# Mixer on one core: rows of B for the product states come through DRAM, and state 14's scan input moves from VectorE's product to TensorE's diagonal blocks

## The chip, the cores and the metric

The kernel runs on one core of one Trainium2 chip, as one launch. The time is the device time of the whole launch in microseconds; the runs shown are repeated executions of the same program, and their median counts. PE is TensorE, ACT is ScalarE, DVE is VectorE, POOL is GpSimd, SP is SyncE (here it only issues transfers).

## The reference

Two sublayers follow each other, on 8 sequences of 1024 rows of 128 values, all in float32. The change lies in the first, a state-space mixer (16 states, 256 inner channels):

```python
xz = layernorm(x) @ W_in.T                      # 128 -> 2 x 256: xc and z
xc = silu(conv_over_4_rows(xc) + conv_b)
dBC = xc @ W_x.T                                # delta (64), Bm (16), Cm (16)
delta = softplus(delta @ W_dt.T + b_dt)
deltaA = exp(delta[..., None] * A)              # A = -exp(A_log), 256 x 16
BX = delta[..., None] * Bm[:, :, None, :] * xc[..., None]
hs = scan of  h = deltaA * h_before + BX        # along the rows, for each channel and state
y = einsum('bldn,bln->bld', hs, Cm) + Dp * xc
x = x + layernorm((y * silu(z)) @ W_out.T)
```

The second is attention over groups of 8 rows and a mixture of 8 experts with one expert per row, each with a norm and a residual. The change doesn't touch its code.

## The kernel before, in words

**Stages.** The mixer runs first (its scans start between 30.8 and 806.4 us), then attention and the routing of rows to experts, then the experts with scatters of the finished rows. The mixer works in 16 steps `g`, each a half sequence of 512 rows (`HALF`), and a step in 16 states `n`. Channels lie on the 128 partitions, in two blocks `c`; the 512 rows lie along the free axis. Every engine has a program of its own (`step(g)` in each engine's block), written by hand in the order of the states; semaphores join them.

**One state.** ACT makes the decay block `abuf` (`decay`, L778, ring of 4). The scan's input BX, two blocks of 128 x 512, must lie in PSUM, in `ps_bx` (two bank pairs; even states use the first pair, `bx_even`). DVE scans both blocks (`scan`, L982) into `hbuf`, a ring of 4 (`RING`). POOL multiplies the two scanned blocks by row n of C, spread over the partitions (`product`, L1169), into `cm`, a ring of 8, and PE sums `cm` over the states in PSUM (`sum_state`, L534). DVE's scan of state n waits until POOL's product of state n - 4 is done, as they share `hbuf`.

**Three ways to make BX** from u = delta * xc (`u`, in SBUF) and B:

- odd states: ACT scales the turned u by a column of B (`scaled`, L789), PE turns it back (L514);
- even states not in `PRODUCT`, which are 2, 6 and 10 (`DIAGONAL`): POOL makes diagonal blocks of B (`diagonal`, L1155, 128 x 512), PE multiplies the turned u by them (`state_in`, L511, eight matmuls a state);
- the states of `PRODUCT`, 0, 4, 8, 12 and 14: PE spreads row n of B over the partitions with four matmuls into the second bank of `bx_even` (L496), and DVE multiplies u by it (`input_product`, L993, one instruction of 1024 elements a partition) into both banks of `bx_even`.

```python
mm = pe.matmul(ps_bx[1][:, j * P:(j + 1) * P],                                     # L496
               bT[:, parity(g), j, n:n + 1].broadcast_to([P, P]), ident[:, :], is_transpose=True, ...)
dve.tensor_tensor(bx_even[:, :, :], u[parity(g)][:, :, :],                         # L993
                  bx_even[:, 1:2, :].broadcast_to([P, CH, HALF]), ALU.mult)
```

In DVE's program `input_product(g, n)` stands behind `scan(g, n - 1)` and ahead of `scan(g, n)`. Before the scan of the state that lies two before a product state, the two channel blocks are scanned in reversed order (L977), so that the bank that PE spreads into comes free first.

**The rows of C.** `dbc` holds delta's projection, then 16 rows of B, then 16 of C. SP stores C's rows to a DRAM tensor (`store_c`, L306, in state 7 of the step before) and loads each, spread over all partitions, 256 KB, into `crep`, a ring of 4 (`load_c`, L316). `load_c(g, n)` waits until POOL's product of state n - 4 is done. SP's queue holds in the same order the loads of x for the step after next, the stores of finished rows and the loads of the residual.

**Else on these engines in a step.** DVE: the gate (L1002, state 3) and delta (L962, state 8). POOL: u (`f_u`, L1140, state 8), the normed input (`normed`, L1146, state 4), the residual sum (`add_residual`, L1182, state 15) and, in the first 8 steps, saving end states (`save`, L1173). In the last stage, which the change leaves alone but whose rows are read below: DVE's L2334 (4 elements, both inputs in SBUF) and L2375 (a sum of two SBUF tiles of 512 elements), POOL's L2416 (a product of two SBUF tiles of 512 elements) and L2403 (a scatter, whose offsets it reads from SBUF). In attention: POOL's L2030 (scalings of 128 elements) and DVE's L1832 (a product of two SBUF tiles of 32 elements). L1022 is a DVE scaling of 4 elements in the mixer's last step; L968 is the first step's u, made by DVE.

Of the kernel before, what the change touches and what calls it, by code (L numbers as in the profile page):

```python
# [19 lines left out]
ALU = mybir.AluOpType  # L20
ACT = mybir.ActivationFunctionType
AX = mybir.AxisListType
F32 = mybir.dt.float32
# [36 lines left out]
def mamba(nc, sem, carrier, banks, pairs, sel, ident, half_neg, x, xt, w_in_t, conv_rows, per_channel, w_x_t, w_dt_t, w_out_t, x1, c_rows, rs, late_loads, s_late,  # L60
# [8 lines left out]
    with ctx:  # L69
# [44 lines left out]
        hstate = sb("hstate", [P, 2 * SEQS * NST * CH])  # L114
        abuf = sb("abuf", [P, RING, CH, HALF])
# [41 lines left out]
        s_crows = sem("c_rows_stored")  # L157
# [12 lines left out]
        s_brep = sem("b_spread")  # L170
# [49 lines left out]
        PRODUCT = (0, 4, 8, 12, 14)  # L220
# [33 lines left out]
        def _(sp_):  # L254
# [45 lines left out]
            def store_c(f):  # L300
                sp_.wait_ge(s_split, f + 1)
                sp_.sem_inc(carrier, 1)
                if past(f, 2):
                    sp_.wait_ge(s_cm, (f - 1) * NST)
                    sp_.sem_inc(carrier, 1)
                sp_.dma_start(c_rows[parity(f)], dbc[BROW + NST:P, :]).then_inc(s_crows, 16)  # L306

            def load_c(g, n):
                k = g * NST + n
                if n == 0:  # L310
                    sp_.wait_ge(s_crows, 16 * (g + 1))
                    sp_.sem_inc(carrier, 1)
                if past(k, RING):
                    sp_.wait_ge(s_cm, k - RING + 1)
                    sp_.sem_inc(carrier, 1)
                sp_.dma_start(crep[:, n % RING, :], c_rows[parity(g), n, :].partition_broadcast(P))\  # L316
                   .then_inc(s_crep[n % RING], 16)
# [26 lines left out]
            def step(g):  # L344
                for n in range(NST):
                    load_c(g, n)
# [56 lines left out]
        def _(pe):  # L403
# [81 lines left out]
            def state_in(g, n):  # L485

                k = g * NST + n
                if n == 0:
                    pe.wait_ge(s_bt, g + 1)
                if isinstance(g, int) and (g, n) == (0, 1):  # L490
                    pe.wait_ge(s_rst, 1)
                if n in PRODUCT:
                    if past(k, 2):
                        pe.wait_ge(s_scan, 2 * (k - 2) + 1)
                    for j in range(TT):
                        mm = pe.matmul(ps_bx[1][:, j * P:(j + 1) * P],  # L496
                                       bT[:, parity(g), j, n:n + 1].broadcast_to([P, P]), ident[:, :], is_transpose=True,
                                       start=True, stop=True)
                    mm.then_inc(s_brep, 1)
                    return  # L500
# [157 lines left out]
            state_in(0, 0)  # L658
# [23 lines left out]
        def _(act):  # L682
# [63 lines left out]
            def f_bT(f):  # L746
                act.wait_ge(s_bt_mm, f + 1)
                if past(f, 2):
                    act.wait_ge(s_diag, (f - 1) * len(DIAGONAL))
                    act.wait_ge(s_ub, (f - 1) * (NST // 2))  # L750
                    act.wait_ge(s_brep, (f - 1) * len(PRODUCT))
# [170 lines left out]
        def _(dve):  # L922
# [47 lines left out]
            def scan(g, n):  # L970
# [6 lines left out]
                for c in (range(CH), reversed(range(CH)))[(n + 2) % NST in PRODUCT]:  # L977
# [8 lines left out]
            def input_product(g, n):  # L986
# [3 lines left out]
                dve.wait_ge(s_brep, g * len(PRODUCT) + PRODUCT.index(n) + 1)  # L990
                if past(g, 1) or n >= 4:
                    dve.wait_ge(s_scan, 2 * (g * NST + n - 2) + 2)
                dve.tensor_tensor(bx_even[:, :, :], u[parity(g)][:, :, :], bx_even[:, 1:2, :].broadcast_to([P, CH, HALF]),  # L993
                                  ALU.mult).then_inc(s_bu, 1)
# [1437 lines left out]
def build(nc, x, xt, w_in_t, conv_rows, per_channel, w_x_t, w_dt_t, w_out_t, wqkv_t, bqk, wo_t, wo_rows, wg_t, rows, biases, norm1, w1, w2,  # L2432
          consts, ids, out):
    x1 = nc.dram_tensor("x1_rows", [SEQS * LENGTH, D], F32, kind="Internal").ap()
    c_rows = nc.dram_tensor("c_rows", [2, NST, HALF], F32, kind="Internal").ap()
# [3 lines left out]
    with ExitStack() as ctx:  # L2439
# [46 lines left out]
        mamba(nc, sem, carrier, banks, pairs, sel, ident, half_neg, x, xt, w_in_t, conv_rows, per_channel, w_x_t, w_dt_t, w_out_t, x1, c_rows, rs, late, s_late,  # L2486
# [103 lines left out]
```

## Time and profile before

| | us |
|---|---|
| median of 3 runs (1162.7 to 1164.03) | 1162.83 |
| the profiled execution: its own time | 1161.04 |
| its span, first to last instruction | 1159.2 |
| busy in the span: PE / DVE / ACT / POOL | 1051.4 / 1044.4 / 973.2 / 932.5 |

The page gives shares of the whole span, which mix the mixer with two later stages. The mixer's steps repeat every 47.8 us, so a stretch of that length, wherever it begins, shows one step. In the views below an instruction that waits for a semaphore shows as idle time of its engine with a releaser behind "<-"; one that was issued and then held shows as a longer duration.

### The profile page before, as it was taken

Reading aid. Unit: us, or ns where it says so; the run is one execution under the profiler, and the core shown is the slowest. Engines: PE = TensorE matmul, PEld = TensorE weight load, DVE = VectorE, ACT = ScalarE, POOL = GpSimd, SP = SyncE. Lnnn points to the kernel's source line nnn. Section 1 sums busy time; section 2 is a strip of 40 time slices with the busy share of each in tenths; the row PEclk is TensorE's granted clock in tenths of the full one; section 3 lists DMA queues with packets and bytes.
Section 4 is the critical chain, followed back from the end, with each engine's and each line's share of the span. In section 5 each row is a group of like instructions: output and inputs, shape, how many; then the busy total and the mean of one; then the engine's idle time right before and its main releaser. Section 6 shows DMA issues by size and latency. Waiting matters only on the chain. (4 is left out here: it accounts for less than half of the span.)

```text
span 1159.2 us, 25745 instructions
## 1 busy us (share of the span) xinstructions
PE 1051.4 (91%) x8362; PEld 882.6 (76%) x8362; DVE 1044.4 (90%) x1993; ACT 973.2 (84%) x2044; POOL 932.5 (80%) x710
## 2 busy tenths in 40 slices
PE   7699999899999999999999999988888887899991
PEld 3488887788878888788788887867566656889991
DVE  6999999899999999999999999998579987688884
ACT  3989999999999999999999999987478885566672
POOL 2499999899999999999899998988437875586655
PEclk9899999999999999999999999989999999999996
DMA  7633333343333433334333333442476656877650
GB/s 201 195 110 120 99 120 99 107 128 93 120 96 120 125 101 120 104 108 123 106 117 114 97 108 99 111 142 71 125 174 152 174 147 179 258 247 246 222 197 27
DMA packets 151746, 156.57 MB, mean 135 GB/s; under 512 B 47136, under 2 KB 97058, under 8 KB 151614
## 3 DMA queue, kind: packets, MB, share of 16 engines
q1 hardware_dynamic: 146270, 142.31, 41.6%
q0 software_dynamic: 5344, 12.63, 3.2%
q8 instruction: 68, 1.11, 0.4%
q14 instruction: 64, 0.52, 0.2%
HBM read 111.42 MB, written 23.20 MB: 116 GB/s over the span
## 5 line engine op out<-in xcount | busy, mean ns | idle before, releaser
L1169 POOL TENSOR_TENSOR cm<-rows_or_blocks 128x1024 f32<-128x1024 f32 x256 | 604.2, 2371 | 75.7 <-DVE rows_or_blocks L982 74.0
L982 DVE TENSOR_TENSOR_SCAN rows_or_blocks<-abuf,hstate,bank_pair 128x512 f32<-128x512 f32 x512 | 612.0, 1260 | 15.8 <-PE bank_pair L511 6.6
L534 PE MATMUL bank_pair<-ident,cm 128*128 128x128 f32 x2048 | 252.6, 273 | 1.3 <-POOL cm L1169 1.3
L534 PEld LDWEIGHTS bank_pair<-ident,cm 128*128 128x128 f32 x2048 | 229.6, 140 | 10.7 <-issue 8.5
L778 ACT ACTIVATE abuf<-delta,aneg 128x512 f32<-128x512 f32 x256 | 166.4, 713 | 4.3 <-DVE rows_or_blocks L982 4.2
L778 ACT ACTIVATE abuf<-xg_or_delta,aneg 128x512 f32<-128x512 f32 x256 | 166.7, 714 | 3.9 <-DVE rows_or_blocks L982 3.0
L514 PE MATMUL bank_pair<-ident,ub 128*128 128x128 f32 x1024 | 136.3, 276 | 10.9 <-ACT ub L789 6.8
L514 PEld LDWEIGHTS bank_pair<-ident,ub 128*128 128x128 f32 x1024 | 117.9, 142 | 29.5 <-issue 19.4
L429 PE MATMUL bank_pair<-xnT,rows_or_blocks 128*128 128x512 f32 x256 | 124.5, 602 | 4.1 <-DVE xnT L955 2.1
L789 ACT ACTIVATE ub<-vs_or_uT,bT 128x256 f32<-128x256 f32 x256 | 108.7, 498 | 0.2
L789 ACT ACTIVATE ub<-uT,bT 128x256 f32<-128x256 f32 x256 | 108.6, 497 | 0.1
L2403 POOL DMA_INDIRECT out<-res,tokens x71 | 71.4, 1005 | 44.5 <-DVE res L2375 28.6
L2065 POOL DMA_INDIRECT routed<-pk,desti x64 | 63.7, 995 | 26.2 <-issue 13.5
L2227 PE MATMUL bank_pair<-d_yT,w_of_tile 128*128 128x128 f32 x568 | 75.4, 276 | 4.7 <-issue 4.7
L2251 PE MATMUL bank_pair<-w,hT 128*128 x568 | 78.5, 281 | 0.0
L2227 PEld LDWEIGHTS bank_pair<-d_yT,w_of_tile 128*128 128x128 f32 x568 | 69.2, 192 | 5.5 <-issue 5.5
L2278 ACT ACTIVATE hT<-bank_pair 128x512 f32<-128x512 f32 x71 | 42.3, 595 | 33.4 <-PE bank_pair L2227 32.6
L2251 PEld LDWEIGHTS bank_pair<-w,hT 128*128 128x128 f32 x568 | 69.1, 192 | 0.8
L429 PEld LDWEIGHTS bank_pair<-xnT,rows_or_blocks 128*128 128x128 f32 x256 | 43.6, 193 | 32.0 <-issue 29.5
L496 PEld LDWEIGHTS bank_pair<-ident,bT 128*128 128x128 f32 x320 | 38.6, 137 | 33.6 <-issue 29.7
L511 PEld LDWEIGHTS bank_pair<-bdiag,uT 128*128 128x128 f32 x384 | 48.6, 197 | 13.2 <-issue 11.2
L511 PEld LDWEIGHTS bank_pair<-bdiag,vs_or_uT 128*128 128x128 f32 x384 | 48.0, 195 | 13.3 <-issue 11.4
(297 smaller groups left out, 1930.6 us busy)
## 6 DMA issues: line engine op xcount, KB each, us to landing
rows_or_blocks<-c_rows SPq DMA_DIRECT2D x256, 256.0 KB, 3.2
w_of_tile<-w SPq DMA_DIRECT2D x71, 256.0 KB
rows_or_blocks<-routed SPq DMA_DIRECT2D x71, 128.5 KB
xT_and_rstd<-in_xt SPq DMA_DIRECT2D x16, 257.5 KB, 3.6
xres<-in_x SPq DMA_DIRECT2D x16, 256.0 KB, 4.1
x_rows<-x1t SPq DMA_DIRECT2D x16, 256.0 KB, 3.6
xg_or_delta<-x_rows SPq DMA_DIRECT2D x16, 256.0 KB, 3.3
v_rows<-vs_or_uT SPq DMA_DIRECT2D x16, 256.0 KB, 2.5
```

The lines of the kernel that those rows point to most:

```text
L429: mm = pe.matmul(bank_xc(f, c)[:, :], w_tap[:, k, c * P:(c + 1) * P], xnT[:, parity(f), k:k + HALF], start=k == 0, stop=k == TAPS - 1)
L511: mm = pe.matmul(dst, uT[parity(g)][:, j, c * P:(c + 1) * P], bdiag[:, ring_of(g, n), j, :], start=True, stop=True)
L514: mm = pe.transpose(dst, ub[:, n // 2 % 2, j, c * P:(c + 1) * P], ident[:, :])
L534: mm = pe.matmul(ps_y[j // 2][:, (j % 2 * CH + c) * P:(j % 2 * CH + c + 1) * P], cm[:, n % CM_RING, c, j * P:(j + 1) * P], ident[:, :], is ...
L778: e = act.activation(abuf[:, n % RING, c, :], delta[parity(g)][:, c, :], ACT.Exp, scale=aneg[:, c, n:n + 1])
L789: i = act.activation(ub[:, n // 2 % 2, j, :], uT[parity(g)][:, j, :], ACT.Copy, scale=bT[:, parity(g), j, n:n + 1])
L982: dve.tensor_tensor_scan(hbuf[:, n % RING, c, :], abuf[:, n % RING, c, :], ps_bx[n % 2 * CH + c][:, :], hstate[:, bass.ds(g * (NST * CH) + ...
L1169: pool.tensor_tensor(cm[:, n % CM_RING, :, :], hbuf[:, n % RING, :, :], c, ALU.mult).then_inc(s_cm, 1)
L2065: pool.indirect_dma_start(out=routed[:, :], out_offset=bass.IndirectOffsetOnAxis(ap=desti[:, j % DEEP, i:i + 1], axis=0), in_=pk[:, j % DE ...
L2227: mm = pe.matmul(ps_h[t % 2][:, k * P:(k + 1) * P], w1[:, t % W1_RING, k * P:(k + 1) * P], yT[:, t % YT_RING, :], start=True, stop=True)
L2251: mm = pe.matmul(dst, hT[:, t % 2, k, :], w["w2"][:, bass.ds(e[t], 1), k, :].rearrange("p o d -> p (o d)"), start=False, stop=k == DF // P ...
L2403: pool.indirect_dma_start(out=out[:, :], out_offset=bass.IndirectOffsetOnAxis(ap=tokens[:, q % 2, i:i + 1], axis=0), in_=res[:, q % 2, i, ...
```

## The change

State 14 leaves `PRODUCT` and so becomes a fourth `DIAGONAL` state. For the four product states that are left, PE's spread is gone: SP stores B's rows beside C's and loads the row, spread over the partitions, into a new SBUF tile `brep`, a ring of 2 (`load_b`, ahead of `load_c` of the same state). DVE's product then reads u and that tile, and still writes both banks of `bx_even`. The reversed order of the two scans goes, and the waits for PE's spread with it.

```diff
@@ -112,6 +112,7 @@
         ub = sb("ub", [P, 2, TT, DI])
         hstate = sb("hstate", [P, 2 * SEQS * NST * CH])
+        brep = sb("b_spread", [P, 2, HALF])
         abuf = sb("abuf", [P, RING, CH, HALF])
         at = 2 * 4 * ROW
         hbuf = arena[:, at:at + RING * CH * HALF].rearrange("p (r c l) -> p r c l", r=RING, c=CH)
...
@@ -154,7 +155,7 @@
         s_xd = sem("skip_scaled")
         s_dbc = sem("dbc_projected")
         s_split = sem("dbc_copied")
-        s_crows = sem("c_rows_stored")
+        s_crows = sem("b_and_c_rows_stored")
         s_crep = [sem(f"c_loaded{i}") for i in range(RING)]
         s_bt_mm = sem("b_turned")
         s_bt = sem("b_turned_copied")
...
@@ -167,7 +168,7 @@
         s_diag = sem("b_diagonal")
         s_ub = sem("u_scaled_by_b")
         s_bx = sem("bx_ready")
-        s_brep = sem("b_spread")
+        s_brep = [sem(f"b_loaded{i}") for i in range(2)]
         s_bu = sem("u_times_b")
         s_a = sem("decay_ready")
         s_scan = sem("scan_done")
...
@@ -217,7 +218,7 @@
             return not isinstance(g, int) or 0 <= g < STEPS
-        PRODUCT = (0, 4, 8, 12, 14)
+        PRODUCT = (0, 4, 8, 12)
         DIAGONAL = tuple(n for n in range(0, NST, 2) if n not in PRODUCT)
         PE_MADE = CH * (NST - len(PRODUCT))
...
@@ -303,7 +304,17 @@
                 if past(f, 2):
                     sp_.wait_ge(s_cm, (f - 1) * NST)
                     sp_.sem_inc(carrier, 1)
-                sp_.dma_start(c_rows[parity(f)], dbc[BROW + NST:P, :]).then_inc(s_crows, 16)
+                sp_.dma_start(bc_rows[parity(f)], dbc[BROW:P, :]).then_inc(s_crows, 16)
+
+            def load_b(g, n):
+                k = g * len(PRODUCT) + PRODUCT.index(n)
+                if n == PRODUCT[0]:
+                    sp_.wait_ge(s_crows, 16 * (g + 1))
+                    sp_.sem_inc(carrier, 1)
+                if k >= 2:
+                    sp_.wait_ge(s_bu, k - 1)
+                    sp_.sem_inc(carrier, 1)
+                sp_.dma_start(brep[:, k % 2, :], bc_rows[parity(g), n, :].partition_broadcast(P)).then_inc(s_brep[k % 2], 16)
             def load_c(g, n):
                 k = g * NST + n
...
@@ -313,7 +324,7 @@
                 if past(k, RING):
                     sp_.wait_ge(s_cm, k - RING + 1)
                     sp_.sem_inc(carrier, 1)
-                sp_.dma_start(crep[:, n % RING, :], c_rows[parity(g), n, :].partition_broadcast(P))\
+                sp_.dma_start(crep[:, n % RING, :], bc_rows[parity(g), NST + n, :].partition_broadcast(P))\
                    .then_inc(s_crep[n % RING], 16)
             def clear_kz(j):
...
@@ -343,6 +354,8 @@
             def step(g):
                 for n in range(NST):
+                    if n in PRODUCT:
+                        load_b(g, n)
                     load_c(g, n)
                     if isinstance(g, int) and g == STEPS - 1:
                         ahead(n)
...
@@ -485,19 +498,10 @@
             def state_in(g, n):
                 k = g * NST + n
-                if n == 0:
-                    pe.wait_ge(s_bt, g + 1)
-                if isinstance(g, int) and (g, n) == (0, 1):
+                if n in PRODUCT:
+                    return
+                if (g, n) == (0, 1):
                     pe.wait_ge(s_rst, 1)
-                if n in PRODUCT:
-                    if past(k, 2):
-                        pe.wait_ge(s_scan, 2 * (k - 2) + 1)
-                    for j in range(TT):
-                        mm = pe.matmul(ps_bx[1][:, j * P:(j + 1) * P],
-                                       bT[:, parity(g), j, n:n + 1].broadcast_to([P, P]), ident[:, :], is_transpose=True,
-                                       start=True, stop=True)
-                    mm.then_inc(s_brep, 1)
-                    return
                 if n in DIAGONAL:
                     pe.wait_ge(s_diag, g * len(DIAGONAL) + DIAGONAL.index(n) + 1)
                 else:
...
@@ -655,7 +659,6 @@
             turn_b(0)
             f_dt(0, 0)
             f_dt(0, 1)
-            state_in(0, 0)
             f_xc(1, 0, range(TAPS))
             f_xc(1, 1, (0, 1))
             turn_rstd(0)
...
@@ -748,7 +751,6 @@
                 if past(f, 2):
                     act.wait_ge(s_diag, (f - 1) * len(DIAGONAL))
                     act.wait_ge(s_ub, (f - 1) * (NST // 2))
-                    act.wait_ge(s_brep, (f - 1) * len(PRODUCT))
                 act.activation(bT[:, parity(f), :, :],
                                m0[:, :].rearrange("p (t r) -> p t r", t=TT)[:, :, BROW:BROW + NST],
                                ACT.Copy).then_inc(s_bt, 1)
...
@@ -974,7 +976,7 @@
                     dve.wait_ge(s_cm, k - RING + 1)
                     if n % 2 == 0 and k - RING < SEQS * NST:
                         dve.wait_ge(s_save, g * (NST // 2) + (n - RING) // 2 + 1)
-                for c in (range(CH), reversed(range(CH)))[(n + 2) % NST in PRODUCT]:
+                for c in range(CH):
                     if n in PRODUCT:
                         dve.wait_ge(s_bu, g * len(PRODUCT) + PRODUCT.index(n) + 1)
                     else:
...
@@ -987,11 +989,12 @@
                 if n == 0:
                     dve.wait_ge(s_u, g + 1)
-                dve.wait_ge(s_brep, g * len(PRODUCT) + PRODUCT.index(n) + 1)
+                k = g * len(PRODUCT) + PRODUCT.index(n)
+                dve.wait_ge(s_brep[k % 2], 16 * (k // 2 + 1))
                 if past(g, 1) or n >= 4:
                     dve.wait_ge(s_scan, 2 * (g * NST + n - 2) + 2)
-                dve.tensor_tensor(bx_even[:, :, :], u[parity(g)][:, :, :], bx_even[:, 1:2, :].broadcast_to([P, CH, HALF]),
-                                  ALU.mult).then_inc(s_bu, 1)
+                dve.tensor_tensor(bx_even[:, :, :], u[parity(g)][:, :, :],
+                                  brep[:, k % 2, :].unsqueeze(1).broadcast_to([P, CH, HALF]), ALU.mult).then_inc(s_bu, 1)
             def gate(t):
...
@@ -2432,7 +2435,7 @@
 def build(nc, x, xt, w_in_t, conv_rows, per_channel, w_x_t, w_dt_t, w_out_t, wqkv_t, bqk, wo_t, wo_rows, wg_t, rows, biases, norm1, w1, w2,
           consts, ids, out):
     x1 = nc.dram_tensor("x1_rows", [SEQS * LENGTH, D], F32, kind="Internal").ap()
-    c_rows = nc.dram_tensor("c_rows", [2, NST, HALF], F32, kind="Internal").ap()
+    bc_rows = nc.dram_tensor("bc_rows", [2, 2 * NST, HALF], F32, kind="Internal").ap()
     rs = nc.dram_tensor("rstd_rows", [STEPS, TAPS - 1 + HALF], F32, kind="Internal").ap()
     v_rows = nc.dram_tensor("v_rows", [2, GT * P, D], F32, kind="Internal").ap()
     routed = nc.dram_tensor("routed", [EXPERTS * CAP + P, ROW], F32, kind="Internal").ap()
```

## Rows read from the trace of the kernel before

**Rows 1.** Busy time of each engine: two steps, start-up, last full step.

```profile
core 0: us, PE busy (x) PEld busy (x) DVE busy (x) ACT busy (x) POOL busy (x), PEclk, DMA share, GB/s
...
273.50:321.30 47.80, 46.51 (x340) 39.40 (x338) 46.28 (x40) 46.05 (x93) 45.16 (x32) 1.00 0.37 112
...
560.30:608.10 47.80, 46.50 (x338) 39.27 (x337) 46.29 (x40) 46.12 (x94) 44.25 (x23) 1.00 0.37 113
...
23.00:63.70 40.70, 31.15 (x158) 22.50 (x157) 35.77 (x100) 33.04 (x60) 22.24 (x19) 0.87 0.60 190
...
732.90:780.70 47.80, 40.12 (x288) 35.87 (x287) 46.35 (x58) 43.52 (x91) 42.59 (x23) 0.89 0.42 128
```

**Rows 2.** Line L962 (delta), odd steps: durations, first and last start.

```profile
L962 DVE SCALAR_TENSOR_TENSOR delta<-xT_or_softplus,bank_pair x8: 1207/1210/1217, 63.7 to 732.9; 128x1024 f32<-128x1024 f32 x8
```

**Rows 3.** Order of time, DVE, one step: start, us, instructions, idle before.

```profile
464.06 1.23 DVE L993 TENSOR_TENSOR bank_pair<-xn_or_u,bank_pair 128x1024 f32<-128x1024 f32 x1 [0.40 <-PE bank_pair L496]
465.43 4.79 DVE L982 TENSOR_TENSOR_SCAN rows_or_blocks<-abuf,hstate,bank_pair 128x512 f32<-128x512 f32 x4
...
493.54 1.20 DVE L993 TENSOR_TENSOR bank_pair<-u,bank_pair 128x1024 f32<-128x1024 f32 x1
```

**Rows 4.** Groups by line, whole span: count, busy us, mean ns, idle.

```profile
L993 DVE TENSOR_TENSOR bank_pair<-u,bank_pair 128x1024 f32<-128x1024 f32 x40 | 48.5, 1213 | 5.7 <-PE bank_pair L496 5.7
...
L511 PE MATMUL bank_pair<-bdiag,uT 128*128 128x128 f32 x384 | 51.7, 287 | 5.1 <-DVE rows_or_blocks L982 5.0
...
L496 PE MATMUL bank_pair<-ident,bT 128*128 128x128 f32 x320 | 48.0, 273 | 1.6 <-DVE rows_or_blocks L982 1.6
...
L1155 POOL TENSOR_SCALAR_AFFINE_SELECT bdiag<-bT 128x512 f32<-128x512 f32 x48 | 30.5, 635 | 17.2 <-ACT bT L752 17.2
...
L968 DVE TENSOR_TENSOR xn_or_u<-xg_or_delta,qT_or_xc 128x1024 f32<-128x1024 f32 x1 | 1.2, 1226 | 0.0
```

**Rows 5.** Lines L982 and L1169: durations, min/median/max ns.

```profile
L982 DVE TENSOR_TENSOR_SCAN rows_or_blocks<-abuf,hstate,bank_pair x512: 1247/1256/1282, 30.8 to 806.4; 128x512 f32<-128x512 f32 x171
...
L1169 POOL TENSOR_TENSOR cm<-rows_or_blocks x256: 2343/2368/2429, 33.4 to 808.9; 128x1024 f32<-128x1024 f32 x128
```

**Rows 6.** C's loads (L316), 200 to 800 us: issue ns, landing.

```profile
L316 SPq DMA_DIRECT2D rows_or_blocks<-c_rows x200: 319/320/343, 199.9 to 797.5; - x100
...
DMA to landing us min/median/max: 3.0/3.2/5.7
```

**Rows 7.** Order of time, POOL, the same step as rows 3.

```profile
482.96 2.37 POOL L1169 TENSOR_TENSOR cm<-rows_or_blocks 128x1024 f32<-128x1024 f32 x1 [1.29 <-DVE rows_or_blocks L982]
```

**Rows 8.** Line L2334, DVE, last stage: durations, min/median/max ns.

```profile
L2334 DVE SCALAR_TENSOR_TENSOR d_shift_b<-d_mv_b,d_rstd_b x18: 128/1126/1454, 1007.2 to 1144.6; 128x4 f32<-128x4 f32 x18
```

**Rows 9.** Order of time: one L2334 on DVE and POOL's product.

```profile
1116.44 1.45 DVE L2334 SCALAR_TENSOR_TENSOR d_shift_b<-d_mv_b,d_rstd_b 128x4 f32<-128x4 f32 x1
...
1116.67 1.20 POOL L2416 TENSOR_TENSOR rows_scaled<-rows_or_blocks,row_params 128x512 f32<-128x512 f32 x1
```

**Rows 10.** Order of time: DVE's L1022 and POOL's product, scan stage.

```profile
759.36 2.37 POOL L1169 TENSOR_TENSOR cm<-rows_or_blocks 128x1024 f32<-128x1024 f32 x1
...
760.61 1.15 DVE L1022 TENSOR_SCALAR b_vare<-b_mv 128x4 f32<-128x4 f32 x1
```

**Rows 11.** Line L2403, POOL, last stage: durations, min/median/max ns.

```profile
L2403 POOL DMA_INDIRECT out<-res,tokens x71: 964/973/1672, 1013.1 to 1151.1; - x71
```

**Rows 12.** Order of time: DVE's sum L2375 and POOL's L2403.

```profile
1040.43 0.69 DVE L2375 TENSOR_TENSOR res<-z_out,rows_or_blocks 128x512 f32<-128x512 f32 x1
1040.53 1.42 POOL L2403 DMA_INDIRECT out<-res,tokens  x1 [0.30 <-issue]
```

**Rows 13.** Order of time: POOL's scalings L2030, DVE's L1832.

```profile
862.52 1.77 POOL L2030 TENSOR_SCALAR xn_or_u<-xg_or_delta,b_rstd,b_shift 128x128 f32<-128x128 f32 x4 [0.34 <-DVE b_shift L1737]
862.64 0.19 DVE L1832 TENSOR_TENSOR eqr<-eq,table 128x32 f32<-128x32 f32 x1
```

More of the change, by code:

```diff
@@ L57, in group_rows, with mamba @@
     return [v[j // (GROUPS // 2), j % (GROUPS // 2)] for j in range(GROUPS)]
-def mamba(nc, sem, carrier, banks, pairs, sel, ident, half_neg, x, xt, w_in_t, conv_rows, per_channel, w_x_t, w_dt_t, w_out_t, x1, c_rows, rs, late_loads, s_late,
+def mamba(nc, sem, carrier, banks, pairs, sel, ident, half_neg, x, xt, w_in_t, conv_rows, per_channel, w_x_t, w_dt_t, w_out_t, x1, bc_rows, rs, late_loads, s_late,
           biases, bias_parts, biases_in, bias_chain, w, arena, front, S, v_rows):
@@ L2485, in build @@
         S = {n: sem("B_" + n) for n in names.split()}
-        mamba(nc, sem, carrier, banks, pairs, sel, ident, half_neg, x, xt, w_in_t, conv_rows, per_channel, w_x_t, w_dt_t, w_out_t, x1, c_rows, rs, late, s_late,
+        mamba(nc, sem, carrier, banks, pairs, sel, ident, half_neg, x, xt, w_in_t, conv_rows, per_channel, w_x_t, w_dt_t, w_out_t, x1, bc_rows, rs, late, s_late,
               w["biases"], w["bias_parts"], biases, bias_chain, w, arena, front, S, v_rows)
```

## The prediction

> **What bounds the kernel now.** The change lies in the scan stage, which is 16 steps of 16 states, so I first read the busy time of each engine step by step [rows 1]. A step is 47.8 us long: the first and the last delta product of one buffer stand (732.9 - 63.7) / 14 apart [rows 2]. In a step without start-up or tail all four compute engines are busy for nearly all of it: PE 46.5, DVE 46.3, ACT 46.1, POOL 45.2 us in the first half of the steps (where POOL also saves states) and 44.3 in the second [rows 1]. So no engine has more than 3.5 us of a step to give, and whatever is added to one of them beyond its own idle time lengthens the step.
>
> Then the order of time on DVE [rows 3]: scans follow each other without gaps, and five times a step a product of u and B stands between them; the one for state 14 (464.06) had to wait 0.40 us for PE's spread of B. Last the groups by line [rows 4] for prices, and the spread of the durations [rows 5]: scans take 1247 to 1282 ns and POOL's products 2343 to 2429 ns, so today DVE and POOL run beside each other undisturbed. Every DVE instruction of the scan stage has at most one full tile from SBUF; its other one comes from PSUM.
>
> **The change part by part.**
>
> *State 14's product goes.* DVE loses 16 instructions of 1.21 us [rows 4], with the 0.40 us wait in front and some 0.14 us until the next scan (1.23 us from 464.06, next scan at 465.43 [rows 3]): DVE's step falls by 1.21 + 0.40 + 0.14 = 1.75, to 46.05 us.
>
> *PE.* Five spreads of four go (20 matmuls), eight diagonal matmuls come. By the groups [rows 4] a spread is 48.0 / 320 = 0.15 us of busy time, a diagonal one 51.7 / 384 = 0.135: PE's step falls by 3.0 - 1.1 = 1.9, to 44.6 us. No end moves.
>
> *POOL* makes one more diagonal block a step, 0.635 us [rows 4]. Its step becomes 45.16 + 0.64 = 45.8 in the first half and 44.25 + 0.64 = 44.9 in the second. ACT makes nothing more or less: 46.05 us, so even without any new cost the step can't fall below about 46.1 us.
>
> *B through DRAM.* The store grows from 16 rows to 32, four loads of 256 KB a step are added on SP's queue, each issued in 0.32 us and landing after 3.0 to 5.7 us in this stage [rows 6]. The load of B for state n is issued when POOL's product of state n - 5 is done, because the load of C before it in SP's program waits for that. POOL's product of state 3 ran from 482.96 to 485.33 [rows 7], and DVE's product of state 8 began at 493.54 [rows 3]: 8.2 us of lead against 0.32 + 0.32 + 5.7 at the most, so the load is hidden. Behind the waits stand only the C loads, which had their own wait for the same count. If POOL fell back by the whole ring of four, the lead would be one state's scan pair, 2 x 1.2 us, and DVE would wait some 1.5 us a product; that is the cover and the price without it.
>
> *Both inputs of the product in SBUF.* This is the step that I think decides. Until now the product read u from SBUF and B from PSUM; after it both come from SBUF. The instruction itself costs the same: the one product of this shape with both inputs in SBUF, at the start where POOL did nothing, took 1.226 us [rows 4]. But beside a working POOL such instructions are held. In the last stage a DVE instruction of 4 elements with two SBUF inputs takes 128 ns at best, 1126 at the median and 1454 at most [rows 8]; in the case shown [rows 9] it started at 1116.44 and ended at 1117.89, and POOL's product of two SBUF tiles ended at 1117.87. In the scan stage itself a DVE scaling of 4 elements (one SBUF input, so not quite the case here) took 1.15 us and ended at 761.76, where POOL's product ended at 759.36 + 2.37 = 761.73 [rows 10]. The reverse is there too: a POOL instruction that takes 973 ns at the median took 1.42 us where it started inside a DVE sum with two SBUF inputs (1040.43 to 1041.12), and ended 0.83 us behind that sum [rows 11, 12]. One pair speaks against it: a 0.19 us DVE product of two SBUF tiles of 32 elements ran at its normal time while POOL ran scalings [rows 13].
>
> No row shows a long DVE instruction against a long POOL one, so I bound it. A product held on POOL's account costs DVE between 0 and 2.37 us; POOL, held on DVE's, between 0 and 1.21 us. For the forecast I take POOL's loss at the full 1.21 us, as [rows 12] is the nearest case (a POOL instruction that starts inside a DVE one waits to its end), and DVE's at the middle, 1.2 us, as [rows 9, 10] show waits to the end of whatever is running. POOL's step is then 45.8 + 4 x 1.21 = 50.6 us in the first half and 44.9 + 4.84 = 49.7 in the second; DVE's is 46.05 + 4 x 1.2 = 50.9. The two agree, and they must nearly: where POOL falls back, the ring of four blocks holds DVE until POOL is the pace, and where POOL is ahead, DVE's waits are short.
>
> The Trainium skill ("SBUF — State Buffer", section "Who interferes with whom") states the rule behind this: a Vector instruction with two SBUF inputs and a GpSimd instruction that reads SBUF exclude each other for the whole instruction, whoever starts first. By that rule the sum is the one made here, as [rows 9, 12] say; by [rows 13] alone it would be that of the first rival.
>
> *Sum.* From 63.7 to 732.9 us lie 14 steps, some 7.5 with saves and 6.5 without: 7.5 x (50.6 - 47.8) + 6.5 x (49.7 - 47.8) = 21 + 12 = 33 us. In the start-up (23 to 63.7) POOL is busy for 22.2 of 40.7 us [rows 1], so two products there cost nothing. In the last steps POOL has 5.2 us idle of 47.8 [rows 1], and DVE, with 46.35 busy, pays its waits less the product saved: 0 to 6, I take 3. Together +36 us. The profiled execution took 1161.04 us for a span of 1159.2; its span would become 1195 and its time 1197. The median of the runs shown, 1162.83, lies 1.8 above it: **1199 us**.
>
> **The rivals.**
>
> *No exclusion at this size (faster).* If only tiny instructions are held, or the product slips in as in [rows 13], the change is what it looks like: DVE's step 46.05, ACT's 46.05, so about 46.3 with the remaining small waits, 1.5 us less. 15 steps give -22: 1141 us (1136 to 1147). For it: [rows 13], and that today's scans and POOL's products run undisturbed [rows 5]. Against it: [rows 8 to 12]. It decides where POOL loses less than about 0.6 us a product, as its step, 45.4 on the mean of both halves, then stays under 47.8. Chance 0.12.
>
> *Only DVE waits.* If the DVE product waits for POOL but never holds POOL, POOL's step stays 45.8, it keeps up, and the waits stay short, about 0.5 us a product: 46.05 + 2 = 48.0, no gain and no loss, about 1162 us (1156 to 1168). For it: nothing shows a POOL product of the scan's length held. Against it: [rows 11, 12]. Chance 0.06.
>
> *DVE waits longer still.* Whole POOL products at each hold (2.37 us), or B's load late because the ring is full (1.5 us): 46.05 + 4 x 2.37 = 55.5, +7.7 us a step, some 1270 us. Against it: a held instruction got in at the end of the very instruction that it met [rows 9, 10], and a POOL that is itself held can't also run through. Chance 0.05.
>
> **How the numbers follow.** The forecast has 0.77. Its own range is 1182 to 1224: eight holds a step (four on either side), each 0.15 us shorter or longer, move it by 1.2 us, and 14 steps by 17. Between it and the second rival lies all that a partial hold would give, so the range reaches down to 1165 and up to 1224; outside lie the first rival, the third, and a rest, together about 0.2. A measurement of this kernel can tell about 0.2% (2.3 us) from no change. Faster is the first rival and a part of the second: 0.14. Within 0.2%: 0.04. Slower: 0.82.
>
> **What would show it.** In the changed profile: the mean of the product's line well over 1.21 us (2 to 2.5), with a wide spread; POOL's products no longer within 2343 to 2429 ns, some over 3 us; each held one ending where the other engine's instruction ends; a step of 50 to 51 us in the first half and about 1 us less in the second; PE and ACT with 4 to 6 us idle in it; no wait of DVE for the B transfers. Wrong, if the product's line stays at 1.21 to 1.23 us with POOL's spread as before: then the step must be near 46.3. If POOL's spread stays and only the DVE product is longer, it is the second rival. If DVE's idle time in front of the product is put down to the transfers, the lead was too short.

## The result and the profile after

The changed kernel takes 1216.42 us (median of 8 runs, 1212.37 to 1219.04) against 1163.17 us for the kernel before in the same session (8 runs): ratio 1.0456, 95% interval 1.0437 to 1.0476, or +53 us. The profiled execution took 1212.81 us, its span is 1211.1 us. All of the loss lies in the scan stage: from the end of POOL's last product with C to the end of the span it is 347.9 us before (811.3 to 1159.2) and 348.2 us after (862.9 to 1211.1), and only the steps are longer.

The line of delta, which gave the step before [rows 2], gives it again: (782.3 - 65.8) / 14 = 51.2 us, 3.4 us more. 15 such steps make 51 us.

```profile
L964 DVE SCALAR_TENSOR_TENSOR delta<-xT_or_softplus,bank_pair x8: 1206/1207/1209, 65.8 to 782.3; 128x1024 f32<-128x1024 f32 x8
```

Busy time by stretch in the changed kernel, which answers to [rows 1]: first a step of the first half and one of the second, then four stretches that follow each other inside a step.

```profile
core 0: us, PE busy (x) PEld busy (x) DVE busy (x) ACT busy (x) POOL busy (x), PEclk, DMA share, GB/s
321.80:373.00 51.20, 47.47 (x334) 40.51 (x333) 49.19 (x39) 46.19 (x93) 49.44 (x32) 0.97 0.40 126
577.80:629.00 51.20, 47.74 (x335) 40.64 (x334) 48.12 (x39) 46.27 (x94) 48.46 (x24) 0.97 0.42 128
...
374.00:376.50 2.50, 0.00 (x0) 0.00 (x0) 2.50 (x4) 2.50 (x6) 2.50 (x3) 1.00 0.37 127
376.50:377.30 0.80, 0.70 (x6) 0.73 (x7) 0.80 (x1) 0.74 (x2) 0.80 (x1) 0.96 0.00 0
377.30:380.70 3.40, 3.40 (x18) 3.40 (x18) 3.40 (x4) 2.93 (x6) 3.40 (x2) 0.51 0.49 161
380.70:384.00 3.30, 3.30 (x32) 3.30 (x31) 3.03 (x4) 2.83 (x5) 3.30 (x4) 1.00 0.21 79
```

Two things stand there. DVE is busy for 2 to 3 us and POOL for 4 us more of a step than before, though DVE has a product less. And PE, which the forecast left alone, stands still for 2.5 us, starts, and then runs at 0.51 of its clock (1.2 GHz instead of 2.4) for 3.4 us: 18 matmuls there, 32 in the 3.3 us after it. The kernel before had a granted clock of 1.00 in the two steps of [rows 1] from 273.50 and 560.30 us. In the changed kernel 13 of the 14 steps from 66 to 783 us have 0.97, as the two above.

The groups by line of the changed kernel (busy us and mean ns after the bar, then idle time before them and what ended it), against [rows 4]:

```profile
L996 DVE TENSOR_TENSOR bank_pair<-xn_or_u,b_spread 128x1024 f32<-128x1024 f32 x32 | 66.0, 2061 | 0.0
L996 DVE TENSOR_TENSOR bank_pair<-u,b_spread 128x1024 f32<-128x1024 f32 x32 | 64.6, 2018 | 0.0
...
L1172 POOL TENSOR_TENSOR cm<-rows_or_blocks 128x1024 f32<-128x1024 f32 x256 | 662.6, 2599 | 58.6 <-DVE rows_or_blocks L984 58.1
...
L515 PE MATMUL bank_pair<-bdiag,vs_or_uT 128*128 128x128 f32 x512 | 73.0, 300 | 22.6 <-DVE rows_or_blocks L984 22.6
L515 PE MATMUL bank_pair<-bdiag,uT 128*128 128x128 f32 x512 | 72.9, 300 | 18.9 <-DVE rows_or_blocks L984 18.9
```

DVE's product (L996) takes 2.04 us on the mean instead of 1.21: its 64 instructions cost 130.6 us, where 80 cost 97 before. The durations of single instructions (min/median/max), against [rows 5]:

```profile
L996 DVE TENSOR_TENSOR bank_pair<-u,b_spread x32: 1202/2162/2872, 88.9 to 846.8; 128x1024 f32<-128x1024 f32 x32
...
L1172 POOL TENSOR_TENSOR cm<-rows_or_blocks x256: 2345/2373/3381, 34.1 to 860.5; 128x1024 f32<-128x1024 f32 x128
```

Most of POOL's products keep their 2.37 us; some take up to 3.38. Who holds whom is in the order of time (start, us, and in brackets the idle time before): the product of state 8 on DVE, POOL beside it, one product of state 4, and PE at the next step's state 8.

```profile
320.04 2.87 DVE L996 TENSOR_TENSOR bank_pair<-u,b_spread 128x1024 f32<-128x1024 f32 x1
322.82 1.21 DVE L964 SCALAR_TENSOR_TENSOR xg_or_delta<-xT_or_softplus,bank_pair 128x1024 f32<-128x1024 f32 x1
...
360.52 1.21 DVE L996 TENSOR_TENSOR bank_pair<-xn_or_u,b_spread 128x1024 f32<-128x1024 f32 x1
...
319.44 2.37 POOL L1172 TENSOR_TENSOR cm<-rows_or_blocks 128x1024 f32<-128x1024 f32 x1
...
321.78 3.33 POOL L1172 TENSOR_TENSOR cm<-rows_or_blocks 128x1024 f32<-128x1024 f32 x1
...
372.09 1.91 PE L538 MATMUL bank_pair<-ident,cm 128*128 128x128 f32 x16
376.60 3.16 PE L515 MATMUL bank_pair<-bdiag,vs_or_uT 128*128 128x128 f32 x16 [2.60 <-DVE rows_or_blocks L984]
```

DVE issues at 320.04 and gets in where POOL's product ends, 319.44 + 2.37 = 321.81; it ends 1.10 us later, at 322.91. POOL's next product, issued at 321.78, is held meanwhile and takes 3.33. So here DVE pays 2.87 - 1.21 = 1.66 us and POOL 3.33 - 2.37 = 0.96. The product of state 4 (360.52) meets no running product of POOL and keeps its 1.21 us. Delta (L964) and the scan of state 8 stand behind that product on DVE, and PE's blocks for state 10 (L515) need the bank pair that this scan reads: 2.60 us of idle PE. The waits of the steps say the same (us in total, times, longest); first the kernel before, 100 to 700 us:

```profile
PE bank_pair L511 <- DVE rows_or_blocks L982: 7.0, 13, 1.0
```

and the changed one, 100 to 770 us, PE's row and DVE's:

```profile
PE bank_pair L515 <- DVE rows_or_blocks L984: 32.1, 13, 2.6
...
DVE rows_or_blocks L984 <- PE bank_pair L518: 13.7, 25, 1.5
DVE ygT L1005 <- PE bank_pair L538: 10.4, 13, 1.0
```

PE loses time at state 10, then works without a gap, and from state 11 to the gate DVE waits for it. The loads of B land in time (landing after 3.1 to 5.3 us, against [rows 6]), and no row has DVE waiting for them:

```profile
L317 SPq DMA_DIRECT2D b_spread<-bc_rows x64: 319/367/1482, 24.8 to 839.5; - x64
...
DMA to landing us min/median/max: 3.1/3.5/5.3
```

### The profile page after: what moved, and what is told of

Its sections match the earlier page's. It is cut to its first block and busy times, and to the rows that moved or that the text cites. A ratio compares the mean times of both kernels' runs of the same rounds, so it can differ in the third digit from the quotient of the medians.

```text
span 1211.1 us, 25746 instructions
## 1 busy us (share of the span) xinstructions
PE 1068.9 (88%) x8298; PEld 901.6 (74%) x8298; DVE 1080.2 (89%) x1977; ACT 977.1 (81%) x2044; POOL 1001.1 (83%) x726
## 5 line engine op out<-in xcount | busy, mean ns | idle before, releaser
L1172 POOL TENSOR_TENSOR cm<-rows_or_blocks 128x1024 f32<-128x1024 f32 x256 | 662.6, 2599 | 58.6 <-DVE rows_or_blocks L984 58.1
L515 PEld LDWEIGHTS bank_pair<-bdiag,vs_or_uT 128*128 128x128 f32 x512 | 69.3, 210 | 33.9 <-issue 32.0
L515 PE MATMUL bank_pair<-bdiag,vs_or_uT 128*128 128x128 f32 x512 | 73.0, 300 | 22.6 <-DVE rows_or_blocks L984 22.6
L515 PEld LDWEIGHTS bank_pair<-bdiag,uT 128*128 128x128 f32 x512 | 69.5, 210 | 29.6 <-issue 28.0
L515 PE MATMUL bank_pair<-bdiag,uT 128*128 128x128 f32 x512 | 72.9, 300 | 18.9 <-DVE rows_or_blocks L984 18.9
```

What stands on the lines that cost most here:

```text
L515: mm = pe.matmul(dst, uT[parity(g)][:, j, c * P:(c + 1) * P], bdiag[:, ring_of(g, n), j, :], start=True, stop=True)
L1172: pool.tensor_tensor(cm[:, n % CM_RING, :, :], hbuf[:, n % RING, :, :], c, ALU.mult).then_inc(s_cm, 1)
```

## The experiments

A step is here that of an ordinary full step, from one delta to the next. The kernel before has 47.7 us by this measure; its mean of 47.8 holds one step of 50.6.

| kernel | us | ratio to before [95%] | step, us (where they differ: 1st / 2nd half) | DVE product, us |
|---|---|---|---|---|
| the change | 1216.42 | 1.0456 [1.0437, 1.0476] | 51.2 | 2.04 |
| e1_b_from_psum | 1171.36 | 1.0067 [1.0047, 1.0087] | 48.15 | 1.21 |
| e2_state14_only | 1184.22 | 1.0165 [1.0138, 1.0192] | 49.0 | 1.21 |
| e3_rows_only | 1198.17 | 1.0296 [1.0269, 1.0324] | 50.2 / 49.2 | 1.75 |
| e4_rows_unused | 1165.01 | 1.0007 [0.9989, 1.0026] | 47.7 | 1.21 |
| e5_pe_filled | 1190.12 | 1.0236 [1.0210, 1.0263] | 49.8 / 48.9 | 2.18 |
| e6_held_at_8 | 1185.10 | 1.0192 [1.0167, 1.0216] | 49.1 / 48.9 | 1.83 at the one |
| e7_held_at_4 | 1180.38 | 1.0151 [1.0116, 1.0185] | 49.1 / 48.7 | 1.21 at the one |
| e8_no_hold_less_pe | 1135.51 | 0.9768 [0.9745, 0.9791] | 45.8 | 1.21 |
| e9_reversed | 1215.82 | 1.0455 [1.0432, 1.0477] | 51.2 | 1.90 |
| e10_tap_moved | 1162.51 | 0.9997 [0.9980, 1.0013] | 47.7 | 1.21 |
| e11_sum_moved | 1193.41 | 1.0290 [1.0256, 1.0324] | 49.8 / 48.9 | 2.18 |
| e12_turns_only | 1195.02 | 1.0296 [1.0267, 1.0325] | 50.0 / 49.6 | 2.14 |

**Without the second SBUF input (e1).** The changed kernel, but the product's second input is a PSUM bank instead of the loaded tile. Nothing fills that bank with B, so B's values are left out of the product states:

```diff
-                dve.tensor_tensor(bx_even[:, :, :], u[parity(g)][:, :, :],
-                                  brep[:, k % 2, :].unsqueeze(1).broadcast_to([P, CH, HALF]), ALU.mult)...
+                b_row = brep[:, k % 2, :].unsqueeze(1) if k == 0 else bx_even[:, 1:2, :]
+                dve.tensor_tensor(bx_even[:, :, :], u[parity(g)][:, :, :], b_row.broadcast_to([P, CH, HALF]), ALU.mult)...
```

> The kernel after, but DVE's product reads its second input from a PSUM bank of the pair that it writes instead of the tile that the transfers fill; transfers, waits, order and state 14's diagonal blocks stay. B's values are left out of the product states that way. Theory (the two SBUF inputs exclude DVE and POOL from each other): the product's line is back at 1.21 us, POOL's products at 2.34 to 2.43 us, the step at 46.1 to 47.0 us, the time at 1140 to 1153 us, faster than the kernel before. Rival 1 (the transfers or their waits cost the time): the time stays at 1210 to 1220 us. Rival 2 (state 14's move to PE costs it, through PE's program): 1190 us or more with the product at 1.21 us.

Busy time of a step, and the groups:

```profile
280.00:328.15 48.15, 46.09 (x335) 38.97 (x334) 45.02 (x38) 45.88 (x93) 45.61 (x32) 1.00 0.44 134
```

```profile
L997 DVE TENSOR_TENSOR bank_pair<-u,bank_pair 128x1024 f32<-128x1024 f32 x32 | 38.6, 1206 | 0.0
...
L1173 POOL TENSOR_TENSOR cm<-rows_or_blocks 128x1024 f32<-128x1024 f32 x256 | 605.0, 2372 | 73.4 <-DVE rows_or_blocks L984 71.7
```

With one SBUF input DVE's product is back at 1.21 us, POOL's at 2.37, the clock at 1.00, as expected. So the second SBUF input costs 1.0456 - 1.0067 = 3.9%, 45 of the 53 us. The time itself missed its range, 1171 us instead of 1140 to 1153: 8 us stay, where the forecast without holds was a gain of 22, so state 14's move saves nothing. DVE is busy for 45.02 of 48.15 us and waits for the rest, on PE (100 to 700 us):

```profile
DVE rows_or_blocks L984 <- PE bank_pair L515: 12.9, 23, 0.6
DVE ygT L1006 <- PE bank_pair L538: 11.6, 12, 1.0
DVE rows_or_blocks L984 <- PE bank_pair L518: 11.3, 13, 3.6
```

**State 14's move alone (e2).** The kernel before with one line of the change:

```diff
-        PRODUCT = (0, 4, 8, 12, 14)
+        PRODUCT = (0, 4, 8, 12)
```

> The kernel before with state 14 moved to the diagonal blocks alone; PE still spreads B for the four product states. Theory: DVE's step falls by 1.75 us to 46.05, POOL's rises to 45.8, PE's rises by 8 x 0.135 - 4 x 0.15 = 0.5 us to 47.0 us, which becomes the pace: step 47.0 to 47.8 us, time 1150 to 1163 us. Rival (state 14's move is what made the change slow): 1190 us or more.

Missed, and it shows why. A step and DVE's waits for PE (100 to 700 us):

```profile
280.00:329.00 49.00, 47.70 (x350) 40.65 (x350) 45.06 (x38) 45.91 (x93) 45.61 (x32) 1.00 0.37 109
```

```profile
DVE rows_or_blocks L982 <- PE bank_pair L511: 32.6, 24, 1.9
```

PE's busy time goes up by 1.2 us a step from [rows 1], to 47.70 of 49.0. The eight matmuls that the program issues for a state by diagonal blocks are 16 instructions in the trace (the x16 of L515 in the order of time above), so 16 x 0.135 = 2.15 us of PE, while the spread that goes with it is 4 x 0.15. DVE then waits up to 1.9 us ahead of scan 14.

**The rows of B alone (e3).** The changed kernel with state 14 kept as a product, held like the others:

```diff
-        PRODUCT = (0, 4, 8, 12)
+        PRODUCT = (0, 4, 8, 12, 14)
```

> The change without its part on state 14: five product states, all with B from the transfers' tile. Theory: five holds a step instead of four. A held product costs in the changed kernel about 0.83 us of DVE and 0.91 us of POOL on the mean, DVE has one product more (1.35 us) and the fifth hold: step 51.2 + 1.35 + 0.8 = 53.3 us, time 1235 to 1260 us. Rival (the holds are a fixed cost of the changed order, not of each product): 1210 to 1220 us plus at most 1.35 us a step, below 1235 us.

```profile
580.00:629.20 49.20, 45.36 (x304) 37.07 (x303) 48.17 (x40) 45.75 (x91) 48.76 (x23) 0.97 0.43 136
```

Missed by both the theory and its rival: 1198 us, so five held products cost less than four held ones and state 14's move. PE is busy 2.4 us less than in the changed kernel's second half (47.74), and POOL makes one block less (0.64 us). So the move of state 14 does harm beside the holds as well, 1.6% in the ratio. In about half of these steps the granted clock still falls (0.97 over the step, against 1.00), and these are hardly longer than their neighbours: 50.18 against 50.15 us, 49.34 against 49.24. With 2.4 us less work on PE the low clock costs next to nothing.

**The transfers alone (e4).** The kernel before, with the larger store and four loads of B a step into a tile that nothing reads:

```diff
+                if k >= 2:
...
+                    sp_.wait_ge(s_bu, (k - 2) // 4 * len(PRODUCT) + (k - 2) % 4 + 1)
...
+                sp_.dma_start(brep[:, k % 2, :], bc_rows[parity(g), n, :].partition_broadcast(P)).then_inc(s_unused[k % 2], 16)
```

> The kernel before with the transfers of B added and nothing reading them: 32 rows stored, four loads of 256 KB a step into a tile of its own. Theory (transfers hidden): within 3 us of the kernel before, step 47.8 us. Rival (queue or DMA contention is part of the loss): 1170 us or more, with waits of POOL for C's loads.

No change that can be measured, so no cost of the transfers shows.

**No hold and less work for PE (e8).** Kernel e1 with taps of the convolution left out:

```diff
-        CONV = (..., ((0, 0),), (), ((0, 1), (0, 2)), ((0, 3),), ((1, 0), (1, 1)), ((1, 2), (1, 3)))
+        CONV = (..., ((0, 0),), (), (), ((0, 3),), ((1, 0),), ((1, 3),))
```

> The kernel with B read from PSUM, and two of the four taps of the convolution left out in the steps from the third on (2 x 2 matmuls of 512 columns, some 3.8 us of PE a step, most of it just ahead of state 14's blocks). Theory (PE's program around states 12 to 15 is what eats the gain of the removed product): DVE's waits for PE before the scans of 13 to 15 and before the gate go, step 46.0 to 46.8 us, time 1138 to 1152 us. Rival (something else than PE sets that step): above 1163 us.

```profile
280.00:325.80 45.80, 42.91 (x326) 37.38 (x325) 44.69 (x38) 45.61 (x93) 45.56 (x32) 1.00 0.46 140
```

With 3.2 us less on PE the step falls by 2.35 us, to where ACT and POOL are full, and beats both kernels (with work left out, so it is no version to keep). The gain that state 14's move was forecast to bring shows only where PE has room. How much of the 2.35 us is the move's own stays open, as the kernel before was not run with the same taps left out; with DVE busy for 46.3 us of a step [rows 1] it could not have come down to 45.8.

**One held product at a time (e6, e7).** Kernel e1 with B from SBUF in state 8 alone, or in state 4 alone:

```diff
-                b_row = brep[:, k % 2, :].unsqueeze(1) if k == 0 else bx_even[:, 1:2, :]
+                b_row = brep[:, k % 2, :].unsqueeze(1) if k == 0 or n == 8 else bx_even[:, 1:2, :]
```

> As the kernel with B read from PSUM, but state 8's product reads the transfers' tile, so that one product of four has both inputs in SBUF (the other three leave B out). Theory: this one is held for 1.4 to 1.7 us on DVE, holds POOL for 1.0 us and lets PE's clock fall once a step: 1.6 to 2.3 us a step, time 1194 to 1206 us. Rival (each of the four products costs a quarter of the 45 us): about 1182 us.

> The same with state 4's product alone reading the transfers' tile. Theory: there POOL has just run out of work, so DVE is not held (1.21 us), POOL's next product is held by 0.9 us, which POOL's idle time covers: 1168 to 1176 us, as without any hold. Rival (a quarter each): about 1182 us.

Both missed: e6 cost less than expected (1185.1, near the rival), and the granted clock, which was expected to fall, stayed at 1.00 there (PE's longest wait for a scan at state 10 is 1.7 us); e7 cost more. In e7 the order of time shows a side that DVE's durations hide:

```profile
299.38 1.21 DVE L997 TENSOR_TENSOR bank_pair<-u,b_spread 128x1024 f32<-128x1024 f32 x1
...
299.54 3.27 POOL L1173 TENSOR_TENSOR cm<-rows_or_blocks 128x1024 f32<-128x1024 f32 x1 [2.16 <-DVE rows_or_blocks L984]
```

DVE came first and was not held at all; POOL, issued 0.16 us later, was held for 0.9 us. That alone raised the time from e1's 1.0067 to 1.0151, 10 us; the two intervals lie apart. The waits (100 to 700 us, PE's row and DVE's) name the way from POOL's delay to the step:

```profile
PE bank_pair L494 <- POOL xn_or_u L1144: 3.3, 6, 0.7
...
DVE rows_or_blocks L984 <- ACT abuf L780: 11.1, 10, 1.5
```

POOL makes u for the next step later. PE's turn of u (L494), which does not wait for POOL in e1, now waits 0.7 us for it (six times for each of u's two buffers), and DVE's scan of state 14 waits 1.45 us for ACT's decay where in e1 it waited 0.57 us for PE. The difference, 0.9 us, is about what the first half's step has grown by.

**PE's gap filled (e5), and its two halves (e11, e12).** In e5, ahead of state 10's blocks, stand the sum over state 5 (8 matmuls that were due a little later) and then 12 turns of the identity (transposes by PE that nobody reads) into a bank that is overwritten:

```diff
-        SUMS = (..., (1, 2), (3, 4), (5,), (6, 7), ...)
+        SUMS = (..., (1, 2), (3, 4), (), (6, 7), ...)
...
+            def fill(f):
+                pe.wait_ge(s_delta, f + 1)
+                for i in range(12):
+                    pe.transpose(m1[:, i % 4 * P:(i % 4 + 1) * P], ident[:, :], ident[:, :])
...
+                    if n == 9:
+                        sum_state(g, 5)
+                        if has(g + 1):
+                            fill(g + 1)
```

> The kernel after, with PE kept at work where it stood idle for 2.6 us in each step (behind the held product of state 8): the sum over state 5 is moved ahead of state 10's blocks, and twelve turns of the identity into a bank that is overwritten next follow it. The output is the same. Theory (the granted clock of 0.5 for 3.4 us a step, seen behind that idle time, is a second cost of the hold): no drop of the clock in the steps, step 49.5 to 50.6 us instead of 51.2, time 1190 to 1208 us. Rival (the holds alone set the step, PE's clock is covered): 1212 to 1220 us.

1190 us, at the low end of the range: 2.2% of the 4.6% is gone. As this changed two things, e11 has the moved sum alone and e12 the turns alone, with the sum in its old place.

> Of the two edits of the run with PE filled (1190 us), only the moved sum: the sum over state 5 stands ahead of state 10's blocks, the 12 turns of the identity are left out. It parts two things that the filled run changed together: useful work of PE that goes into the gap (8 matmuls, 1.04 us a step), and the granted clock after the gap. PE's gap should shrink from 2.6 to some 1.6 us. If the drop of the clock is what counts and still comes after this gap, the step gains at most the moved 1.04 us: 1200 to 1214 us. If the clock stays at full speed with the shorter gap, 1186 to 1196 us, as with the turns.

> The other half: the 12 turns of the identity after delta, the sum over state 5 left in its old place. The turns do nothing for the output and cost PE up to 1.6 us. If they keep the clock at full speed, PE wins back the 1.7 us that 3.4 us at half speed cost it, and pays for them only what reaches beyond the gap: 1190 to 1204 us. The rival, that the gain of the filled run was the moved sum alone: no gain here, 1214 to 1228 us. If the clock still drops, as 1.3 us of the gap stay empty ahead of the turns, also 1214 or more, and the clock's part stays undecided by this run.

Both came out as the clock has it. Two steps of e11, and PE at state 10 in order of time:

```profile
322.00:371.80 49.80, 46.84 (x330) 39.07 (x329) 49.40 (x39) 46.21 (x93) 49.48 (x32) 0.98 0.42 129
572.00:620.90 48.90, 46.30 (x335) 38.96 (x334) 48.45 (x39) 46.23 (x93) 48.46 (x25) 1.00 0.44 131
```

```profile
320.32 2.24 PE L520 MATMUL bank_pair<-bdiag,uT 128*128 128x128 f32 x16 [1.91 <-DVE rows_or_blocks L991]
```

and of e12:

```profile
318.00:368.00 50.00, 47.55 (x344) 40.25 (x344) 48.95 (x39) 46.30 (x93) 49.38 (x32) 1.00 0.41 126
```

```profile
318.00 1.53 PE L491 MATMUL bank_pair<-ident 128*128 128x128 f32 x12 [1.31 <-DVE xg_or_delta L972]
319.37 2.15 PE L520 MATMUL bank_pair<-bdiag,uT 128*128 128x128 f32 x16
```

The 16 matmuls of L515 took 3.16 us in the changed kernel and take 2.15 behind the turns. The turns do no work for the output and even add to PE's busy time, and yet the ratio falls from 1.0456 to 1.0296, 1.6% or 19 us: that part of the price is the clock's, and not that of the idle time. In two steps of e11's first half the clock still fell (0.97); they took 50.6 and 50.3 us against 49.8, and the 16 matmuls at 370.12 in one of them took 3.64 us, against the 2.24 above. With the clock kept, e11 also shows what the forecast was about. POOL and DVE are busy for 49.48 and 49.40 of 49.80 us, and for 48.46 and 48.45 of 48.90 in the second half: now these two, which hold each other, are the pace, and the halves differ by 0.9 us, as they do not in the changed kernel.

**The reversed order (e9)** of the two scans, put back into the changed kernel:

```diff
-                for c in range(CH):
+                for c in (range(CH), reversed(range(CH)))[(n + 2) % NST in PRODUCT]:
```

> The changed kernel, with the reversed order of the two scans put back ahead of the product states. The theory (the holds, and what they do to PE) gives this order no part in the loss, as PE no longer spreads into the second bank: the same time as the changed kernel, 1212 to 1220 us, ratio 1.043 to 1.049. The rival, that the order itself costs or saves (the scan that POOL or PE waits for now ends later), would show as a change of 0.1 us or more in each of 15 steps: under 1210 us or over 1222.

The order has no part in the loss: 1215.82 against 1216.42 us.

**A tap moved (e10).** An attempt to make the kernel before faster, by its one wait ahead of product 14 (the text below names the direction the wrong way round; the edit moves one tap, two matmuls in the trace, from behind state 12 to behind state 13, later in PE's program):

```diff
-        CONV = (..., ((0, 1), (0, 2)), ((0, 3),), ...)
+        CONV = (..., ((0, 1),), ((0, 2), (0, 3)), ...)
```

> The kernel before, with one part of the convolution (4 matmuls of a later step's input) moved in PE's program from behind state 13 to behind state 12. The small runs without holds say that PE's order in states 10 to 15 sets the pace: in the kernel before DVE waits 0.40 us for PE's spread ahead of product 14, and everything else in the step is full. If that wait is what the step has to give, it becomes 47.4 to 47.7 us and the kernel 1156 to 1161 us (before: 1162 to 1164). The rival, that PE as a whole is the pace (46.5 of 47.8 us busy) and the wait only moves to another state: 1162 to 1165 us, with DVE's idle time ahead of scan 13 or 15 in place of product 14.

The rival holds, though the wait moved elsewhere than it said. DVE's waits, 100 to 700 us:

```profile
DVE rows_or_blocks L982 <- PE bank_pair L511: 10.0, 12, 0.9
DVE bank_pair L993 <- PE bank_pair L496: 3.8, 1, 3.8
```

The wait ahead of product 14, 0.40 us in [rows 3], is gone from the steps; the one for L511 has grown to 0.9. So in the kernel before DVE waits for PE as a whole, and not for its order at one place. No version here that computes the reference beat the kernel before clearly.

## Why the prediction was right, and where it failed

**Both inputs of the product in SBUF: right, and the deciding step.** e1 takes the second SBUF input away and 45 of 53 us go with it. The Trainium skill ("SBUF — State Buffer", section "Who interferes with whom") has a Vector instruction with two SBUF inputs and a GpSimd instruction that reads SBUF shut each other out, first come first served, and says that one with at most one SBUF input, outside the modes that use both ports, does not contend. The trace agrees on both: 2.87 and 3.33 us at 320 to 325 us, 1206 and 2372 ns in e1, and in e7 POOL as the one that is held.

*The sizes* were somewhat too high. DVE's product is held by 2.04 - 1.21 = 0.83 us on the mean (forecast 1.2), POOL loses (2599 - 2372) x 256 / 64 = 0.91 us per product of DVE (forecast 1.21). POOL's step at full clock is 49.8 / 48.9 us in e11, where the forecast said 50.6 / 49.7. So the step that the forecast described is there, 0.8 us shorter, once PE's clock is kept. The ring of four blocks, by which the forecast tied DVE to POOL, has no part in it: DVE waits for POOL's products once in the changed kernel, 0.6 us (100 to 770 us), and not at all in e11. The holds themselves tie the two.

**"PE": failed.** The forecast took the eight matmuls of the program for a diagonal state at the trace's price of one, where the trace has 16, and from "No end moves" on it dropped PE. The x384 of L511 in [rows 4] is the group of one buffer of u, that is of 8 steps: 384 / (8 x 3) = 16 a state. By these prices PE's step falls by 3.0 - 2.15 = 0.85 us, not 1.9, and e1 shows 0.4, 46.09 against 46.5. More weighty is where: the spreads stood all over the step, the new blocks come ahead of scan 14, where DVE then waits for PE (up to 1.9 us in e2, 0.6 in e1).

**"State 14's product goes": failed.** DVE's work does fall, to 45.02 us in e1, but the 1.75 us do not come off the step, as DVE waits for PE instead (e1: +8 us where the first rival had -22; e2: +19). In e8, with room on PE, a gain of that size is there. So the first rival could not have happened even without any exclusion.

**What the forecast did not see: PE's clock.** It expected PE and ACT to have 4 to 6 us idle, harmlessly. But one of the held products stands ahead of a scan that PE waits for, PE's idle time comes in one piece of 2.6 us, and the granted clock then falls to 1.2 GHz (0.51) for 3.4 us in the step shown, and likewise in 13 of 14 steps. Keeping the clock takes 1.6% off by itself (e12, 19 of the 53 us), and 1.7 to 2.2% where the sum over state 5 fills the gap too (e11, e5, 19 to 26 us). The Trainium skill ("TensorE: Matmul & The Clock Gate", section "HAM oscillation — how this bites in real kernels") describes a wait of TensorE in each round of a loop, there for a transfer, after which every round starts at the low clock. The trace agrees that the clock is lost anew in nearly each round; it differs in the start, as PE begins at 0.96 here and is at 0.51 only 0.7 us later, and the measurement decides. The clock is also why the halves do not differ: PE, not POOL, was the pace, with 47.47 us busy and waits of 2.6, 0.7 and 0.4 us, together the step of 51.2.

**"B through DRAM" and "POOL": right.** e4 puts the transfers at 1.0007, and L317 has no one waiting. POOL's fourth block and its busy step of 45.61 us in e1 are the 45.8 of the forecast.

**The sum.** The forecast was +36: +58 for the holds on a gain of 22. The runs show +8 for state 14's move without the holds, +19 to +26 through PE's clock, and the remaining 19 to 26 for the holds themselves. That the forecast came so close is thus in part luck: a gain too good and a cost too high stood against each other, while a third term was missing. How the clock's part and the direct one split to better than 7 us stays open, since e5 and e11 also move work of PE into the gap, and e12 adds some.

The range held the time, and the chance on slower was on the right side; of the marks named in advance, the two spreads of durations, the pairs that end together and the absence of waits for B came, the step of 51 us came for another reason, and a difference of the halves of about 1 us came only in e3, e5 and e11.

## What to carry to other kernels

Before a DVE operand is moved from PSUM to SBUF, look at what POOL does beside it: here one more SBUF input cost each of the two engines 0.8 to 0.9 us a product on the mean, and 1.66 and 0.96 us in the pair shown, and the saved matmuls did not pay for that. Count an operation's instructions by the x in the order of time, not by a group that may hold half of the buffers. And where an added delay lies ahead of something that PE waits for, look at the granted clock in the stretch behind it: an idle time of PE of 2.6 us cost more than its own length here, though only where PE was the pace (e3 lost next to nothing by the low clock).

## What the hardware showed that was not expected

- Turns of the identity that nobody reads made the changed kernel 1.6% faster (e12), as they kept the granted clock at 1.00 behind a wait: 16 matmuls in 2.15 us instead of 3.16.
- In the step shown the drop does not come with the wait but 0.7 us after work had begun again: 0.96 in 376.5 to 377.3, then 0.51 until 380.7.
- A hold can leave DVE's own durations untouched: in e7 the product keeps 1.21 us and only POOL pays, 3.27 us for 2.37, and yet the kernel is 0.8% slower than e1.
